# Weight loads issued from GpSimd instead of SyncE in a fused three-layer kernel

**Trace summary.** How to read it: one execution, slowest core, us unless ns; L and a number is a source line. 1 busy time by engine, 2 the same in 40 slices (tenths; PEclk the granted TensorE clock), 3 DMA queues, 4 the chain that set the end, 5 groups by cost and what they waited for, 6 DMA issues and landing times.

```text
span 740.0 us, 10322 instructions
## 1 busy us (share of the span) xinstructions
PE 702.8 (95%) x3683; PEld 333.5 (45%) x3683; DVE 475.6 (64%) x1003; ACT 360.3 (49%) x458; POOL 204.5 (28%) x526
## 2 busy tenths in 40 slices
PE   5999999999999999999999999999999999979685
PEld 2444454444454444445444444445444444434241
DVE  5999686857675755666574666567475566554631
ACT  6867875455455352535545352644635254554210
POOL 1110334322233150423224042322414142422100
PEclk9999999999999999999999999999999999989898
DMA  9966223234343251514334151624323241413221
GB/s 334 279 155 195 42 51 64 54 71 95 74 97 72 61 93 44 101 39 97 72 70 100 37 102 29 112 44 87 67 50 63 58 82 30 82 29 68 62 63 43
DMA packets 171722, 62.27 MB, mean 84 GB/s; under 512 B 163632, under 2 KB 163632, under 8 KB 171664
## 3 DMA queue, kind: packets, MB, share of 16 engines
q1 hardware_dynamic: 171664, 61.56, 37.6%
HBM read 16.97 MB, written 4.19 MB: 29 GB/s over the span
## 4 chain that ended last, share of the span: by engine, by line
PE 74%; DVE 7%; ACT 5%; POOL 5%; issue 4%; DMA 3%; SPq 0%; DVEq 0%; POOLq 0%; ACTq 0%
PE ps L539 14%; PE ps L541 14%; PE ps L540 14%; PE ps L631 10%; PE ps L632 10%; PE ps L635 10%; ACT signs L812 3%; POOL small L472 2%; DVE mem L1135 1%; DVE small L1137 1%; DMA mem<-w_a 1%; DMA mem<-mem 1%; POOL small L470 1%; POOL small L468 1%; POOL small L469 1%
## 5 line engine op out<-in xcount | busy, mean ns | idle before, releaser
L812 ACT ACTIVATE signs<-mem,small 128x1376 bf16<-128x1376 f32 x112 | 161.3, 1441 | 154.7 <-POOL small L472 131.9
L631 PE MATMUL ps<-w_b_hi,pt_hi 128*128 128x512 f16 x256 | 98.5, 385 | 6.8 <-DMA pt_hi<-p_hi 5.8
L539 PE MATMUL ps<-w_a_hi,xt_f 128*128 128x512 f16 x256 | 98.1, 383 | 1.7 <-DVE w_a_lo L1019 1.7
L632 PE MATMUL ps<-w_b_lo,pt_hi 128*128 128x512 f16 x256 | 98.4, 384 | 0.0
L540 PE MATMUL ps<-w_a_hi,xt_f 128*128 128x512 f16 x256 | 98.0, 383 | 0.0
L541 PE MATMUL ps<-w_a_lo,xt_f 128*128 128x512 f16 x256 | 98.0, 383 | 0.0
L539 PE MATMUL ps<-w_u_hi,xt 128*128 128x512 f16 (+1 forms) x192 | 69.7, 363 | 2.5 <-DVE mem L1114 2.5
L541 PE MATMUL ps<-w_u_lo,xt 128*128 128x512 f16 (+1 forms) x192 | 69.5, 362 | 0.0
L540 PE MATMUL ps<-w_u_hi,xt 128*128 128x512 f16 (+1 forms) x192 | 69.5, 362 | 0.0
L540 PE MATMUL ps<-w_g_hi,xt 128*128 128x512 f16 (+1 forms) x192 | 68.5, 357 | 0.0
L541 PE MATMUL ps<-w_g_lo,xt 128*128 128x512 f16 (+1 forms) x192 | 68.5, 357 | 0.0
(11 more groups left out here) (136 smaller groups left out, 1219.8 us busy)
## 6 DMA issues: line engine op xcount, KB each, us to landing
x<-x SPq DMA_DIRECT2D x14, 256.0 KB, 3.6
out<-x SPq DMA_DIRECT2D x14, 256.0 KB, 2.3
mem<-w_g SPq DMA_DIRECT2D x4, 688.0 KB, 12.5
mem<-w_u SPq DMA_DIRECT2D x4, 688.0 KB, 4.8
mem<-w_d SPq DMA_DIRECT2D x5, 512.0 KB, 4.7
mem<-w_a SPq DMA_DIRECT2D x4, 512.0 KB, 6.2
mem<-w_b SPq DMA_DIRECT2D x4, 512.0 KB, 9.3
pt_hi<-p_hi SPq DMA_TRANSPOSE x32, 3.2
```

The source lines that it names most:

```text
L539: pe.matmul(dst, x_hi, w_hi, start=start, stop=False)
L631: pe.matmul(dst, x_hi[:, c, :], hi[m.name][:, c, :], start=c == 0, stop=False)
L632: pe.matmul(dst, x_hi[:, c, :], lo[m.name][:, c, :], start=False, stop=False)
L812: act.activation(signs[:, :], mags[t % 2], ACT.Sign, bias=thr, scale=-1.0, accum_out=bal).then_inc(counted, 1)
```

**Starting point.**

| what | value |
|---|---|
| median of three runs | 741.9 us |
| profiled execution, its own time | 742.14 us |
| its span | 740.0 us |
| busy share PE / DVE / ACT / POOL | 95% / 64% / 49% / 28% |
| PE busy of 0-12, 12-17, 17-23 us | 4.62, 3.35, 5.23 us |
| PE busy of 23-45, 45-57, 57-76 us | 22.00, 9.61, 19.00 us |
| waits of PE after 23 us and before 120 us | 1.4 us for ACT L775 (w_u squares), 1.0 us for DVE L1101 |
| SyncE issue of the four w_b loads | at 4.22 us, 2.37 us long |
| end of the low parts of w_b, of w_g | 41.4 us, 64.4 us |
| first `aim` on GpSimd | 75.98 us |
| median from issue to landing, w_a / w_b / w_g / w_u / w_d | 6.2 / 9.3 / 12.5 / 4.8 / 4.7 us |
| mean DMA rate in 0-12, 12-17, 17-23 us | 296, 397, 423 GB/s |

**Reference program.**

```python
def lora(x):                       # x: [2048, 512], 64 experts of rank 16
    scores = x @ Wr.T
    top_vals, top_idx = top_k(scores, 16)
    G = zeros(N, 64).at[rows, top_idx].set(softmax(top_vals))
    h = einsum('nd,krd->nkr', x, A)
    return einsum('nkr,kdr->nd', h * G[:, :, None], B) * 2.0

def mlp(x):                        # I = 1376
    s = silu(x @ w_gate.T)
    s = where(among the 688 smallest |s| of its row, 0, s)
    return (s * (x @ w_up.T)) @ w_down.T

x = x + 0.5 * lora(layernorm(x))
x = x + mlp(layernorm(x))
x = x + 0.5 * lora(layernorm(x))
```

**Change tried.** The loads of w_b, w_g, w_u and w_d are taken from SyncE's program and put into GpSimd's, between its `rstd` jobs, each behind waits of its own. SyncE keeps w_r, w_a, all of x, the transposes and the stores.

```diff
@@ SyncE
-            def load_w(m, *pieces):
-
-                for n in pieces:
-                    c, k, rows = m.pieces[n]
+            def load_w(m):
+                for n, (c, k, rows) in enumerate(m.pieces):
                     src = dram[m.name][c * P:c * P + (k - 1) * P + rows, :]
                     sp.dma_start(staged(m, c, k, rows), src.rearrange("(c p) w -> p c w", c=k)
                                  ).then_inc(w_loaded[m.name][n], 16)
-
-            def load_u(n):
-
-                last = (n + 1) * I - 1
-                if last < AT_B:
-                    wait_low(sp, MA, len(MA.pieces) - 1)
-                else:
-                    wait_low(sp, MB, MB.piece_of((last - AT_B) // D))
-                load_w(MU, n)
-
-            def load_d(n):
-
-                c, k, rows = MD.pieces[n]
-                wait_low(sp, MG, min(((c + k) * D - 1) // I, DC - 1))
-                load_w(MD, n)
...
             load_x(0)
-            load_w(MR, 0)
-            load_w(MA, 0, 1, 2, 3)
+            load_w(MR)
+            load_w(MA)
             load_x(1)
-            load_w(MB, 0, 1, 2, 3)
             load_x(2)
             load_x(3)
-            load_w(MG, 0, 1, 2, 3)
+            turn_x(1, 2)
             load_x(4)
-            turn_x(1, 2)
-            load_u(0)
             turn_p_hi(0)
             turn_x(1, 3)
-            load_u(1)
             turn_p_lo(0)
-            load_u(2)
-            turn_p_hi(1)
             load_x(5)
             load_x(6)
-            turn_p_lo(1)
-            load_u(3)
+            turn_p(1)
             turn_p_hi(2)
             turn_x(1, 4)
             turn_p_lo(2)
             turn_x(2, 0)
-            turn_p_hi(3)
-            load_d(0)
-            load_d(1)
-            turn_p_lo(3)
-            load_d(2)
-            load_d(3)
-            load_d(4)
-            load_d(5)
+            turn_p(3)
             turn_x(2, 1)
@@ GpSimd
+            def load_w(m, n):
+                c, k, rows = m.pieces[n]
+                src = dram[m.name][c * P:c * P + (k - 1) * P + rows, :]
+                pool.dma_start(staged(m, c, k, rows), src.rearrange("(c p) w -> p c w", c=k)
+                               ).then_inc(w_loaded[m.name][n], 16)
...
             rstd(1, 0)
+            pool.wait_ge(w_loaded["a"][1], 16)
+            for n in range(len(MB.pieces)):
+                load_w(MB, n)
             rstd(1, 1)
+            for n in range(len(MG.pieces)):
+                load_w(MG, n)
             rstd(1, 2)
             rstd(1, 3)
+
+            wait_low(pool, MB, len(MB.pieces) - 1)
+
+            for n in range(len(MU.pieces)):
+                if n >= 2:
+                    pool.wait_ge(w_loaded["u"][n - 2], 16)
+                load_w(MU, n)
             rstd(1, 4)
             rstd(2, 0)
+
+            wait_low(pool, MG, len(MG.pieces) - 1)
+            load_w(MD, 0)
+            load_w(MD, 1)
             rstd(2, 1)
+            for n in range(2, len(MD.pieces)):
+                pool.wait_ge(w_loaded["d"][n - 2], 16)
+                load_w(MD, n)
             aim(0)
```

**Forecast.** The prediction took TensorE to set the steady-state time, so the change could act only by shifting the start-up. Its terms, -0.5 + 0.5 + 0.5 + 0.5, gave about +1 us: 742.9 us, range 739.8 to 747.0 us.

**Effect.** The kernel now needs 0.6% more time.

The changed kernel took 746.02 us (median; 743.34 to 750.01), the kernel before beside it 742.02 us (740.41 to 745.56). The ratio is 1.006, with a 95% interval of 1.0038 to 1.0083. So the time rose by about 4.0 us. The prediction had +1 us, and 746.02 lies near the upper end of its range.

A forecast was written before the change was run, and what follows sets the result against it.

The forecast's parts named there:

- Shorter SyncE queues free the transposes, but TensorE was not waiting for them.: Transposes in SyncE's queue: fewer loads ahead of them would free them, with no gain counted since TensorE did not wait.
- w_a landing earlier, -0.5 us: Start-up: with w_b no longer queued right behind, w_a could land up to 1 us earlier; 0.5 us counted as gained.
- GpSimd's issues of w_b: Start-up on GpSimd: issues from near 8.3 us, 0.6 to 1.2 us each, costing the variance job little or nothing.
- The job behind the w_u loads, +0.5 us: GpSimd's job at 45.73 us would move to about 48.6 to 49.5, VectorE wanting it at 49.12; 0.5 us lost.
- The job behind the first w_d loads: GpSimd's job of 57.44 us would end near 66.8, 1.3 us late for VectorE, delaying the silu step; 0.5 us lost.
- The first threshold job held by the last w_d loads, +0.5 us: GpSimd's job at 75.98 us would be held about 1 us, perhaps 0.5 us of it on the path.
- The lower figure of 740.2 us: Strongest way to a gain: w_a lands 1.5 us earlier and GpSimd's delays fit in slack; faster had chance 0.20.

**Why the prediction was right in direction and too small.**

**Main cause of the outcome.** The four w_u loads (688 KB each) went into GpSimd's queue, where they run beside the transposes of SyncE's queue. In the changed kernel's trace the transpose of `p_hi` issued at 47.77 us took 11.55 us to land, where it had taken 3.0. ScalarE, which may not overwrite `p_hi` before, waited 4.51 us, and the last w_u piece itself took 10.7 us to land; TensorE waited 6.44 us in place of 1.39 for the squares of w_u; then its granted clock was 0.50 for some microseconds, which cost 1.66 us more. That trace is of an execution of 749.87 us, 3.9 us above the median, and no trace shows a median one. By the times: with only the w_u loads moved the kernel took 749.87 us (7.9 over the kernel before), and with them alone put back it took 743.35 us (1.3 over), against 746.02 for the whole change.

**It is the second queue, not the later time.** With the w_u loads issued as late as in the changed kernel but by SyncE, in the transposes' own queue, the time was 742.90 us and the transpose took 5.7 us (traced in an execution of 741.95 us, one of the shorter ones). With them early again, but in GpSimd's queue, it was 747.53 us, and another transpose took 8.06 us. Out of ScalarE's hardware queue it was 745.55 us, with 8.4 us for the transpose. The Trainium skill, page "DMA: Bandwidth & Descriptors", section "Queues, rings and completion order", says that each of the 16 DMA engines takes turns between the queues that have work, a whole packet at a time, and that a completion count is written only after all earlier writes of that DMA engine, across its queues. The traces agree in kind: a transpose slows down with loads in another queue (11.55 us against 3.0). Which of the two rules gives the 11.55 us no run here separates.

**Step by step.**

- "Shorter SyncE queues free the transposes, but TensorE was not waiting for them." This is the step that failed. It looked at the order of issue and left out that a load in another queue can still slow a transpose. The transposes beside the w_u loads got slower, not freer, and one of them had less room than the absence of waits suggested: ScalarE's program holds the squares of w_u behind the next write of `p_hi`, and TensorE waits for these squares already (1.39 us before). So the only slack was ScalarE's, 3.6 us in the trace before: a landing of 5.7 us cost no wait, one of 8.4 us cost 1.76, one of 11.55 us cost 4.51.
- w_a landing earlier, -0.5 us: measured 0.12 us (ScalarE's last square of w_a starts at 10.45 and not at 10.57 us).
- GpSimd's issues of w_b, at 0.6 to 1.2 us each, without harm to the variance job at 12.25 us: 0.79 us each, and the job started at 12.13 us. Right.
- The job behind the w_u loads, +0.5 us: it started at 48.98 us, and VectorE waited 0.32 us for it. Its place in time was within the 48.6 to 49.5 us forecast (though at the forecast's own 1.2 us an issue that range would have reached 51.0 us). What it cost the kernel no run separates from the collision that the same loads made.
- The job behind the first w_d loads, 1.3 us late for VectorE and +0.5 us on the path: VectorE waited 1.61 us in the changed kernel. With w_u back on SyncE, where nothing hides it, VectorE waited 1.60 us and TensorE 0.8 us at the silu step. The mechanism was right and its size a little low: TensorE's room was taken as 0.9 us, and in the trace before the silu step ends at 74.37 us and the matmul that waits for it starts at 75.14 us, 0.77 us later. This is most of what is left when w_u does not collide (0.9 to 1.3 us in all, which the intervals hardly tell from zero).
- The first threshold job held by the last w_d loads, +0.5 us: it started at 83.09 us, which is 75.98 plus the shift of 7.06 us, within 0.05. No cost.

Without the collision these terms come to an estimated 0.7 to 1.0 us (-0.1, up to 0.3, 0.8 and 0), near the +1 us forecast, but in part because two misses cancel: the 0.5 us gained on w_a and the 0.5 us lost at the first threshold job were both near zero. So the sum lacked one term, the collision, which is worth roughly 3 us of the 4.0 in the median (746.02 - 743.35 = 2.7, or 746.02 - 742.90 = 3.1). It is not steady: the changed kernel's executions spread over 6.7 us. The kernel before spread over 5.2 us in the same set, but eleven of its twelve were within 2.2 us.

That 746.02 us lies in the range of 739.8 to 747.0 us is luck. Its upper end was set for slow issues on GpSimd, and those took only 0.54 to 0.79 us each; the collision that brought the time there was not in it. The lower figure of 740.2 us was also mis-added: 1.5 us less than 741.9 us is 740.4 us.

**What to carry to other kernels.**

Moving a load to another engine's queue does not take it out of the way of the transfers left behind; it takes it out of their order. Before such a move, list the small, latency-bound transfers (here transposes of 3 us) that will be in flight beside the big load, and for each follow who waits for its landing, the engine that wants to overwrite its source included. Where such a transfer is close to the path, keep the big load in the same queue: here that alone took the loss from 4.0 to about 1 us. Placing the load where nothing small is in flight may serve too, but no run here tried it; merely moving it earlier in the second queue did not help (747.53 us).

**What the runs showed of the hardware that was not expected.**

A transpose of 256 KB landed in 3.0 to 4.7 us with no weight load beside it, and in at most 6.1 us with 688 KB loads in its own queue. With such loads in another queue the longest in each trace took 8.06 to 12.65 us; others beside them took less, such as 4.8 and 6.3 us. In the changed kernel the DMA share and the rate in that stretch look like this (windows, as above):

```profile
52.00:56.00 4.00, 3.83 (x19) 1.64 (x17) 3.90 (x9) 2.88 (x3) 0.00 (x0) 1.00 1.09 110
```

Against it, from the kernel with w_u late in SyncE's queue and, in the second row, from the kernel before, where only two transposes run in this stretch:

```profile
52.00:56.00 4.00, 3.97 (x20) 1.66 (x18) 3.90 (x6) 4.00 (x6) 0.00 (x0) 1.00 1.05 301
...
52.00:56.00 4.00, 3.48 (x18) 1.47 (x15) 3.97 (x5) 4.00 (x5) 0.00 (x0) 1.00 0.68 131
```

With the engines' share about the same (1.09 and 1.05), the two queues together moved 110 GB/s and the single queue 301; the transposes of the kernel before, with no load beside them, moved 131. With only w_u moved to GpSimd it was 96 GB/s, and with w_u in ScalarE's queue 153. SyncE also spent 5.41 us in issuing the transpose at 53.49 us, where most take 1.23 us. The collision thus costs more than a fair sharing of the rate would: in this trace the transpose and the last load both took long, 11.55 and 10.7 us, and in the trace with one queue (of a short execution) the same two took 5.7 and 6.2 us.

A long TensorE wait cost more than its length: behind the 6.44 us wait, the granted clock of 0.50 added 1.66 us, and with a wait of 3.31 us, in the kernel with w_u early in GpSimd's queue, the mean granted clock of 36 to 44 us was 0.79. Behind the waits of 1.0 and 1.39 us in the kernel before it stayed at 1.00.
